# Second layer's experts write finished rows by an accumulating scatter, in place of a combining stage

### What does this kernel compute?

```python
def _L1_ffn_ref(hidden_states, Wr, br, W1, W2):      # B, S, H, FFN, E = 2, 512, 256, 1024, 8
    x = hidden_states.reshape(-1, h)
    route = jax.nn.sigmoid(x @ Wr + br)
    max_prob = jnp.max(route, axis=1, keepdims=True)
    max_ind = jnp.argmax(route, axis=1)
    out = jnp.zeros_like(x)
    for e in range(n_experts):
        mask = (max_ind == e)[:, None].astype(x.dtype)
        y = jax.nn.gelu(x @ W1[e], approximate=False) @ W2[e]
        out = out + mask * y
    out = out * max_prob
...
    h = _layernorm(x, axis=-1) * (1 + cb) + sb
    x = x + gb * _L1_ffn_ref(h, L1_ffn_Wr, L1_ffn_br, L1_ffn_W1, L1_ffn_W2)
    return x
```

### What does the change do?

The output tensor gets 39 x 128 rows more behind the 4096 (they receive the rows of empty slots and are not returned). `X` is stored to the output during the second attention (`x_out`). The rows of `HB` become twice as long: behind the normalized row lies the gate row of its batch entry, written while the first layer's results are merged (`gates_out`), so that one gather brings both. Routing makes for each slot its token's probability (`PP`) by VectorE products and 32 more matmuls. In the experts VectorE, in place of ScalarE's copy, makes `YO` as product x probability x gate row (`gated`). The scatter goes to the output and adds to what lies there. Each of these scatters waits until the one before it has landed, and all wait until `X` is stored. The ring of gathered rows grows from 4 to 6 and is freed by `gated`. The combining stage of the second layer, with its loads and the store of `X`, is gone.

```diff
-                self.HB = dram(f"HB{l}", [T, 2 * D], f16)
-                self.YT = dram(f"YT{l}", [(CH * NT + self.NS) * 128, D])
+                self.HB = dram(f"HB{l}", [T, 4 * D if l else 2 * D], f16)
+                self.YT = out if l else dram(f"YT{l}", [(CH * NT + self.NS) * 128, D])
...
+            def gates_out(p):
+                sp.wait_ge(s["gw"], p + 1)
+                for b in (2 * p, 2 * p + 1):
+                    e.dma_start(M[1].HBv[:, 4 * b:4 * b + 4, 2 * D:], bc(GW[p % 2].bitcast(f16)[:, b % 2, :], 1, 4)).then_inc(st_g[p % 2], 16)
+            def x_out(n):
+                sp.wait_ge(s["wx"], n + 1)
+                e.dma_start(ov[:, out_tile(n), :], X[:, out_tile(n), :]).then_inc(st_x, 16)
...
+                if c >= 2:
+                    for n in range(4 * c - 8, 4 * c - 4):
+                        x_out(n)
...
-            for g in range(3):
-                rows_back(1, g)
-            for i in range(NT):
-                if i % 4 == 3:
-                    sp.wait_ge(s["cb_x"], NT + (i + 1) // 2)
-                    sp.wait_ge(s["cb_y"], (i + 1) // 2)
-                    e.dma_start(ov[:, i - 3:i + 1, :], X[:, i - 3:i + 1, :]).then_inc(st_o, 16)
-                    if i // 4 + 3 < NT // 4:
-                        rows_back(1, i // 4 + 3)
-            sp.wait_ge(st_o, 16 * NT // 4)
+                if n + 17 < NT:
+                    x_out(n + 17)
+            sp.wait_ge(st_x, 16 * NT)
+            for k in range(2):
+                sp.wait_ge(st_y[k], slot_base[1]["y"][k] + 16 * len(range(k, M[1].NS, 2)))
...
+                    for n in range(4):
+                        pe.wait_ge(s["rt"], rt_at[1, "AP", n])
+                        for r in range(8):
+                            m = mm(m_.pp, m_.S1[n][:, :, r], m_.AP[n][:, :, :, r], n == 0 and r == 0, n == 3 and r == 7)
+                    m.then_inc(s["pp_ps"], 1)
...
                         pe.wait_ge(s["y"], at(l, "y") + j - 1)
+                    else:
+                        pe.wait_ge(s["rt"], rt_at[l, "PP"])
...
+                if t in T_GW:
+                    p = T_GW.index(t)
+                    if p >= 2:
+                        pe.wait_ge(s["gw"], p - 1)
+                    for b in (2 * p, 2 * p + 1):
+                        m = gate(1, 1, ps[p % 2][:, 256 * (b % 2):], b)
+                    m.then_inc(s["gw_ps"], 1)
...
+                    e.tensor_copy(m_.PH, GV[0]).then_inc(n, 1)
+                    n = c.next()
+                    tt(m_.PL, GV[0], m_.PH, ALU.subtract).then_inc(n, 1)
+                    dve.wait_ge(s["rt"], c.n)
+                    for u in range(4):
+                        for k, p in enumerate((m_.PH, m_.PL)):
+                            tt(m_.AP[u][:, k], m_.A0[u], bc(p[:, 8 * u:8 * u + 8], 1, NS), ALU.mult).then_inc(s["rt"], 1)
+                        c.n += 2
+                        rt_at[l, "AP", u] = c.n
...
+                    dve.wait_ge(s["pp_ps"], 1)
+                    n = c.next()
+                    e.tensor_copy(m_.PP, m_.pp[:, 0, :]).then_inc(n, 1)
+                    n = c.next()
+                    tt(m_.PP, m_.PP, m_.pp[:, 1, :], ALU.add).then_inc(n, 1)
+                    rt_at[l, "PP"] = c.n
...
+                def gated(j):
+                    dve.wait_ge(s["dn_ps"], at(l, "dn_ps") + j + 1)
+                    dve.wait_ge(ld_hi[j % 6], slot_base[l]["hi"][j % 6] + 16 * (j // 6 + 1))
+                    if j >= 2:
+                        dve.wait_ge(st_y[j % 2], slot_base[l]["y"][j % 2] + 16 * (j // 2))
+                    e.scalar_tensor_tensor(out=m_.YO[j % 2], in0=ps[4 + j % 2][:, 0:256], scalar=m_.PP[:, j:j + 1],
+                                           in1=m_.HIN[j % 6][:, 2 * D:].bitcast(fp32), op0=ALU.mult, op1=ALU.mult).then_inc(s["y"], 1)
...
-            def combine(i):
-                y4, gk = M[1].YI[i // 4 % 3], ps[3 + i // 4 % 3]
-                y = y4[:, 0, i % 4, :]
-                dve.wait_ge(s["cb_a"], at(1, "cb_a") + i + 1)
-                dve.wait_ge(s["g_ps"], at(1, "g_ps") + i // 4 + 1)
-                tt(y, y, gk[:, 0:256], ALU.mult).then_inc(s["cb_m"], 1)
-                if i % 2 == 0:
-                    dve.wait_ge(s["cb_m"], NT + i + 1)
-                    tt(X[:, i, :], X[:, i, :], y, ALU.add).then_inc(s["cb_y"], 1)
...
+                    if j:
+                        gated(j - 1)
+                gated(m_.NS - 1)
...
-            def down(l, j):
-                act.wait_ge(s["dn_ps"], at(l, "dn_ps") + j + 1)
+            def down(j):
+                act.wait_ge(s["dn_ps"], j + 1)
                 if j >= 2:
-                    act.wait_ge(st_y[j % 2], slot_base[l]["y"][j % 2] + 16 * (j // 2))
-                copy(M[l].YO[j % 2], ps[4 + j % 2][:, 0:256]).then_inc(s["y"], 1)
+                    act.wait_ge(st_y[j % 2], 16 * (j // 2))
+                copy(M[0].YO[j % 2], ps[4 + j % 2][:, 0:256]).then_inc(s["y"], 1)
...
-                    if j:
-                        down(l, j - 1)
-                down(l, NS - 1)
-            def combine(i):
-                g = i // 4
-                act.wait_ge(ld_yi[g % 3], slot_base[1]["yi"][g % 3] + 16 * (g // 3 + 1))
-                y = M[1].YI[g % 3][:, 0, i % 4, :]
-                e.activation(y, y, ACT.Copy, scale=M[1].GV[0][:, i:i + 1]).then_inc(s["cb_a"], 1)
...
-                ring, turned = len(m_.HIN), (t - 4 if l else t // 2 - 2) + 1
+                ring = len(m_.HIN)
                 pool.wait_ge(s["rt"], rt_at[l, "gi"])
-                if t >= ring:
-                    pool.wait_ge(s["tn_ps"], at(l, "tn_ps") + turned)
+                if t >= ring and l:
+                    pool.wait_ge(s["y"], at(l, "y") + t - ring + 1)
+                elif t >= ring:
+                    pool.wait_ge(s["tn_ps"], t // 2 - 1)
                 e.indirect_dma_start(m_.HIN[t % ring], None, m_.HB, bass.IndirectOffsetOnAxis(m_.gi[:, t:t + 1], 0)).then_inc(ld_hi[t % ring], 16)
...
-                e.indirect_dma_start(m_.YT, bass.IndirectOffsetOnAxis(m_.yi[:, t:t + 1], 0), m_.YO[t % 2], None).then_inc(st_y[t % 2], 16)
+                to = bass.IndirectOffsetOnAxis(m_.yi[:, t:t + 1], 0)
+                if l:
+                    pool.wait_ge(st_x, 16 * NT)
+                    if t:
+                        pool.wait_ge(st_y[(t - 1) % 2], slot_base[l]["y"][(t - 1) % 2] + 16 * ((t - 1) // 2 + 1))
+                    e.indirect_dma_start(m_.YT, to, m_.YO[t % 2], None, compute_op=ALU.add).then_inc(st_y[t % 2], 16)
+                else:
+                    e.indirect_dma_start(m_.YT, to, m_.YO[t % 2], None).then_inc(st_y[t % 2], 16)
             def first_experts():
...
-            def combine(i):
-                if i % 2:
-                    pool.wait_ge(s["cb_m"], at(1, "cb_m") + i + 1)
-                    tt(X[:, i, :], X[:, i, :], M[1].YI[i // 4 % 3][:, 0, i % 4, :], ALU.add).then_inc(s["cb_x"], 1)
...
-    out = nc.dram_tensor("out_0", (T, D), fp32, kind="ExternalOutput").ap()
+    out = nc.dram_tensor("out_0", (T + 39 * 128, D), fp32, kind="ExternalOutput").ap()
```

More of the change, by code:

```diff
@@ L24 @@
 sc_ps sc hr hs_hi hs_hp hs_lo hT_ps hT hT_d lg_ps rw_hi rw_lo rt rt_a rt_p rt_ps it a1_a mp_ps
-tn_ps hTc up_ps su um ut_hi ut_lo dn_ps y g_ps cb_a cb_s cb_m cb_x cb_y
+tn_ps hTc up_ps su um ut_hi ut_lo dn_ps y g_ps cb_a cb_s cb_m cb_x
+pp_ps gw_ps gw
 n_xn n_xa n_xT n_v n_hi n_lo pj_ps qk rl_ps qt seld pm pm_d s_ps sm mx_ps e_ps e_sb vm vm_p vr rcp fin
@@ L83, in slots @@
             return [ctx.enter_context(nc.semaphore(f"{name}{i}")) for i in range(n)]
-        ld_c, ld_w, ld_r, ld_aw, ld_ew, st_o = slots("ld_c", 1)[0], slots("ld_w", 2), slots("ld_r", 1)[0], slots("ld_aw", 1)[0], slots("ld_ew", 1)[0], slots("st_o", 1)[0]
+        ld_c, ld_w, ld_r, ld_aw, ld_ew, st_x = slots("ld_c", 1)[0], slots("ld_w", 2), slots("ld_r", 1)[0], slots("ld_aw", 1)[0], slots("ld_ew", 1)[0], slots("st_x", 1)[0]
         ld_x, ld_u = slots("ld_x", 5), slots("ld_u", 3)
@@ L89, in program @@
         ld_cv, st_cv = slots("ld_cv", 2), slots("st_cv", 2)
-        st_hb, ld_hi, st_y, ld_yi = slots("st_hb", 4), slots("ld_hi", 4), slots("st_y", 2), slots("ld_yi", 3)
+        st_hb, ld_hi, st_y, ld_yi = slots("st_hb", 4), slots("ld_hi", 6), slots("st_y", 2), slots("ld_yi", 3)
+        st_g = slots("st_g", 2)
         st_ow, ld_oi = slots("st_ow", 2), slots("ld_oi", 6)
@@ L262, in __init__ @@
                 self.wi = area(self.NG).bitcast(i32)
+                self.PP = area(NS) if l else None
                 base = area.at
@@ L288, in __init__ @@
                 self.s_lo, self.s_hi = area(CH, NT, dt=f16), area(CH, NT, dt=f16)
-                self.A0 = area.ring(2, NS, 8, dt=f16)
-                self.S1 = over.ring(3, 128, 8, dt=f16)
+                self.A0 = area.ring(4 if l else 2, NS, 8, dt=f16)
+                late = Area(27648)
+                self.S1 = late.ring(4, 128, 8, dt=f16) if l else over.ring(3, 128, 8, dt=f16)
+                self.AP = late.ring(4, 2, NS, 8, dt=f16) if l else None
```

(86 more changed lines are left out.)

### What does the profiler show before the change?

How to read it: one execution, slowest core, us unless ns; L and a number is a source line. 1 busy time by engine, 2 the same in 40 slices (tenths; PEclk the granted TensorE clock), 3 DMA queues, 4 the chain that set the end, 5 groups by cost and what they waited for, 6 DMA issues and landing times.

```text
span 1831.8 us, 38349 instructions
## 1 busy us (share of the span) xinstructions
PE 1578.2 (86%) x13740; PEld 1173.7 (64%) x13740; DVE 1139.9 (62%) x1766; ACT 967.2 (53%) x2400; POOL 1071.8 (59%) x949
## 2 busy tenths in 40 slices
PE   6699999988999999999999468788878765799992
PEld 5465666565888888888888333344433234799991
DVE  7778888875433334333444586999999997322224
ACT  5678888742544444444444275444444336455553
POOL 4647777631333333333543599999997975455543
PEclk9899999985999999999999778999998977799996
DMA  5013443245333322333532420011111243566665
GB/s 208 24 38 110 130 130 120 75 141 194 99 105 105 99 94 88 103 104 99 174 105 70 150 70 1 23 30 27 30 27 58 75 133 110 188 240 236 232 223 193
DMA packets 130625, 204.16 MB, mean 111 GB/s; under 512 B 44864, under 2 KB 90960, under 8 KB 125328
## 3 DMA queue, kind: packets, MB, share of 16 engines
q1 hardware_dynamic: 114368, 132.22, 22.9%
q0 software_dynamic: 16080, 69.48, 11.2%
HBM read 138.09 MB, written 63.57 MB: 110 GB/s over the span
## 4 chain that ended last, share of the span: by engine, by line
PE 64%; POOL 13%; DVE 9%; issue 5%; DMA 2%; ACT 2%; SPq 0%; POOLq 0%; DVEq 0%; ACTq 0%
PE ps L735 61%; POOL BIG L2295 11%; DVE BIG L1300 5%; DVE BIG L1799 2%; DMA BIG<-YT 1%; PE ps L852 1%; POOL BIG L2499 1%; PE ps L1016 1%; ACT BIG L1850 1%; POOL X L2295 1%; DMA BIG<-HB,BIG 1%; PE ps L1085 0%; DVE BIG L1777 0%; DMA HB<-BIG 0%; PE ps L912 0%
## 5 line engine op out<-in xcount | busy, mean ns | idle before, releaser
L735 PE MATMUL ps<-BIG 128*128 128x256 f16 (+9 forms) x11272 | 1280.9, 287 | 116.5 <-DVE BIG L1777 45.1
L735 PEld LDWEIGHTS ps<-BIG 128*128 128x128 f16 (+3 forms) x11272 | 967.9, 101 | 389.3 <-issue 73.0
L2295 POOL TENSOR_TENSOR BIG<-BIG 128x256 f16<-128x256 f32 (+6 forms) x547 | 736.0, 1382 | 426.9 <-ACT BIG L1850 409.4
L1300 DVE TENSOR_TENSOR BIG<-BIG 128x512 f16<-128x512 f32 (+9 forms) x334 | 269.8, 816 | 278.2 <-ACT BIG L1850 274.5
L1850 ACT ACTIVATE BIG<-BIG 128x512 f16<-128x512 f32 (+3 forms) x543 | 329.2, 661 | 213.4 <-DVE BIG L1300 181.7
L1850 ACT ACTIVATE BIG<-ps 128x64 f32<-128x64 f32 (+7 forms) x791 | 278.3, 415 | 255.8 <-PE ps L735 219.2
L1300 DVE TENSOR_TENSOR BIG<-BIG,ps 128x512 f32<-128x512 f32 (+2 forms) x212 | 125.6, 596 | 263.7 <-PE ps L735 247.1
L1300 DVE TENSOR_TENSOR BIG<-ps,BIG 128x512 f32<-128x512 f32 (+2 forms) x389 | 277.0, 774 | 15.1 <-PE ps L735 13.8
L2437 POOL DMA_INDIRECT YT<-BIG x109 | 108.7, 998 | 192.2 <-ACT BIG L1850 191.6
L1799 DVE TENSOR_REDUCE BIG<-BIG 128x160 f32<-128x2560 f32 x64 | 181.7, 2839 | 0.0
L2431 POOL DMA_INDIRECT BIG<-HB,BIG x109 | 108.3, 994 | 70.6 <-DVE BIG L1300 39.2
(11 more groups left out here) (141 smaller groups left out, 924.4 us busy)
## 6 DMA issues: line engine op xcount, KB each, us to landing
WD<-BIG SPq DMA_DIRECT2D x80, 256.0 KB, 2.4
BIG<-in_v SPq DMA_DIRECT2D x32, 512.0 KB
BIG<-in_w SPq DMA_DIRECT2D x24, 512.0 KB
BIG<-WD SPq DMA_DIRECT2D x32, 384.0 KB, 7.5
BIG<-YT SPq DMA_DIRECT2D x24, 512.0 KB, 4.9
HB<-BIG SPq DMA_DIRECT2D x64, 128.0 KB, 2.6
WG<-BIG SPq DMA_DIRECT2D x32, 256.0 KB, 3.2
BIG<-WD SPq DMA_DIRECT2D x16, 512.0 KB, 5.1
```

What stands on the lines that cost most here:

```text
L735: return e.matmul(o, lhsT, rhs, start=start, stop=stop, skip_group_check=True)
L1300: return e.tensor_tensor(o, a, b, op)
L2295: return e.tensor_tensor(o, a, b, op)
```

### How fast was the old version?

| | us |
|---|---|
| device time, median of 3 (lowest, highest) | 1834.51 (1829.15, 1835.49) |
| profiled execution: its own time | 1833.54 |
| profiled execution: its span | 1831.8 |
| TensorE matmul busy in the span | 1578.2 (86%) |
| VectorE / ScalarE / GpSimd busy | 1139.9 / 967.2 / 1071.8 |

### What did the forecast say?

TensorE was taken to bound the second layer's experts at 5.52 us a step, with a pure tail behind. Saving 29 us there, less 2 to 3 us, gave net 26.5 us: 1834.5 - 26.5 = 1808 us, range 1798 to 1850.

### Faster or slower?

New time over old: 0.9964, so close to no change.

| us | before | after |
|---|---|---|
| device time, median of 20 (lowest, highest) | 1832.41 (1828.91, 1837.66) | 1826.25 (1819.44, 1830.97) |
| profiled execution: its own time | 1833.54 | 1819.44 |
| profiled execution: its span | 1831.8 | 1817.7 |

The ratio is 0.9964 with a 95% interval of 0.9954 to 0.9974: 6.6 us faster, where 26.5 us were forecast. The time after lies inside the forecast's range, which is wide, but the gain is a quarter of the forecast. The kernel's times also spread more than before, over 11.5 us in place of 8.8, and the profiled execution is the shortest of the 20; the median has 6.8 us more.

A forecast was written before the change was run, and what follows sets the result against it.

The forecast's parts named there:

- The removal of the combining stage: Tail behind the last matmul: loads, gates, additions and stores up to the span's end go; 29 us saved.
- The end: After the last matmul: the last scatter waits for the one before, 2 x 4.8 us, then about 1 us, ending at 1802.5.
- The probability products in routing and the gate rows: In routing and in the merge: added work, estimated to cost 2 to 3 us.
- The step that failed: Second layer's experts: a 4.8 us accumulating scatter fits into a 5.52 us step, so the stage keeps TensorE's pace.
- The 4.8 us: Serial scatters in the experts: an accumulating one also reads its rows, so estimated at twice the plain 2.41 us.
- the weights would mostly drain first: Shared queue in the experts: 1 MB of weights a step, issued some 4 us ahead, mostly drains before the scatter.
- The rival that was named: Experts: scatter landing 7 us after issue sets the step; 58 us added against 29 saved, about 1864 us; slower: chance 0.21.

### Why the forecast of the tail was right and the forecast of the stage wrong

The main cause of the outcome: the change took 29 us off the tail, and the expert stage gave most of it back, 235.5 us in place of 219.7 us in the profiled executions, because the experts' weights came late for TensorE. The chain of accumulating scatters made GpSimd issue them later, and the doubled gather and the accumulation loaded the queue and the DMA engines that carry them. With half the weights loaded, and everything else of the change kept, the kernel ran 1.4% faster than before (1808.93 us) and TensorE waited for nothing in 200 us of the stage; with all the weights it is 0.36% faster (1826.25 us).

- The removal of the combining stage was sized at 29 us. Right: from the last matmul to the end of the span it is 38.6 us before and 9.6 us after. The end was estimated as two accumulating landings in a row, and that its sum came out is in part luck: from the issue of the second last scatter to that of the last it was 4.5 us (3.7 us of landing and 0.8 us to the next issue) where 4.8 us were assumed, and from there to the end 7.0 us where 5.8 us were.
- The probability products in routing and the gate rows were given 2 to 3 us. Not shown either way: the experts' up products begin at 1573.5 us before and, in the traces of the changed kernel and of its six edits, anywhere from 1572.0 to 1579.0 us.
- The step that failed: an accumulating scatter of 4.8 us fits into a step of 5.52 us, so the stage keeps TensorE's pace, at a cost of 0. It cost 15.8 us in the profiled execution (219.7 us before, 235.5 us after), which was the shortest. By the ratio the kernel gave back 29 - 6.6, some 22 us; how much of the 6 us between the two lies ahead of the stage is not shown. Three things in that step were wrong.
- First, the wait between scatters. The 4.8 us were twice a plain landing with little else in flight. Under load an accumulating scatter on the chain landed 4.7 to 6.3 us after its issue, and the next issue came 0.8 us later, a term that the sum had not: 5.9 us a step over the stage, more than TensorE's 5.52. That the weights would mostly drain first, issued 4 us ahead of the scatter, was misread too: in the kernel before they are issued 3.0 us ahead (1604.05 and 1607.01 us) and land 5.9 us after their issue. The rival that was named (a landing of 7 us, and 1864 us) had the mechanism, but a landing that is too long. Without this wait the kernel took 1817.49 us, about 10 us less by the ratios.
- Second, the doubled gather was left out of the sum. It makes a step's traffic 1.44 MB in place of 1.31 MB. With the gather back at 128 KB and the chain kept the kernel took 1812.71 us, about 12 us less by the ratios. At the mean of 240 GB/s that the stage moved, 1.44 MB take 6.0 us, but that this rate is a ceiling is not shown: the DMA engines were busy for 0.82 of the time. Without the chain the smaller gather brought 1810.13 against 1817.49 us, and there the intervals of the two ratios overlap.
- Third, the weights were assumed to have room, and it was not measured. Before, weights issued at 1604.05 us were needed at 1611.9 us, 7.9 us behind the issue, and the median landing was 5.9 us: 2 us to spare. After, weights issued at 1605.39 us were needed at 1612.3 us, 6.9 us later. The scatter ahead of them had waited for the landing of the one before, and its issue takes 1.62 us in place of 0.99 us. They landed after 8.46 us, and TensorE stood for 1.6 us. Of 18 such waits in 200 us of the stage 14 ended 6.7 to 7.6 us after the issue of the weights, which the room of before would have covered. Loads that overran 7.9 us were there before too (8.7 us each), but TensorE stood for only two in the same 200 us.
- Accumulation itself was the suspect that proved the smaller. With plain scatters in the chain the time was 1817.25 us, with plain scatters and no chain 1816.77 us, with accumulating ones and no chain 1817.49 us. Accumulation matters through the chain: with plain scatters only one of them waited for a landing in 200 us of the stage.

That the gather stands ahead of the weights follows from the order of issue on GpSimd. The Trainium skill, in "DMA: Bandwidth & Descriptors", section "Two DMAs through the same engine are not ordered", says that within one queue of one DMA engine descriptors start in order. The one landing of 8.46 us behind more bytes, against a median of 5.9 us before, fits this; it does not show it, as two loads of the kernel before took 8.7 us behind fewer.

The wait for the earlier scatter concerns disjoint rows here, since each slot has its own destination row. The Trainium skill, in "DMA: Bandwidth & Descriptors", section "Rules for kernel authors", asks for a wait on the earlier DMA's semaphore where an accumulating DMA and another access touch the same bytes. No run here has two scatters to the same bytes; the runs show only what the wait costs.

Open is the rest: with the gather at 128 KB and no chain the stage still took 228.0 us in the profiled execution, where it was 219.7 us before, and TensorE waited for 8.7 us in 200 us of it. The later issue of the weights is not all of that, as six of its nine waits ended over 7.9 us after the issue. How much is the accumulating scatters' own time on the DMA engines (share 0.75, and 0.68 before, at no more GB/s) was not tried.

### What carries over to other kernels?

Before a tail is moved into a stage that looks bound by the tensor engine, add up the bytes that the stage will move in a step, and read from the trace how long its loads have between landing and use, by the longest landings and not by the median alone: here 0.13 MB more a step met some 2 us of room, and two loads had overrun it already. A wait for a landing in a loop turns a latency into a pace, so it is to be compared with the step under load, with the issue behind it, and not with the idle landing. And a wider gather that saves an operation elsewhere is paid on the queue on which the critical loads travel.

### What did the hardware show that was not expected?

- An accumulating indirect scatter of 128 KB took GpSimd 1.62 us to issue, a plain one 0.99 us. It landed 3.7 us after its issue at the end, with little else in flight, and the plain one after 2.4 us.
- GpSimd's issue of the weights took a median of 0.94 us before, without the chain and with half the weights, and 1.33 us after. Why is not shown.
- In the stage the DMA share rose from 0.68 to 0.82 while the rate stayed at 237 and 240 GB/s. With plain scatters, chain or not, and the same bytes it was 0.73 and 0.71: the accumulation shows as busy time of the DMA engines. It does not show in the bytes of the queue. With plain scatters this queue moves the same 74.60 MB of the whole kernel in 17328 packets, with accumulating ones in 21072:

```profile
q0 software_dynamic: 17328, 74.60, 12.3%
```
